# M and the whole last pass moved behind the last block, with x added on GpSimd

**Trace summary.** How to read it: one execution, slowest core, us unless ns; L and a number is a source line. 1 busy time by engine, 2 the same in 40 slices (tenths; PEclk the granted TensorE clock), 3 DMA queues, 4 the chain that set the end, 5 groups by cost and what they waited for, 6 DMA issues and landing times.

```text
span 1126.2 us, 24183 instructions; the slowest of 8 cores (1120.4 to 1126.2 us)
## 1 busy us (share of the span) xinstructions
PE 1098.4 (98%) x8392; PEld 710.1 (63%) x8392; DVE 628.3 (56%) x1080; ACT 300.8 (27%) x713; POOL 135.3 (12%) x164
## 2 busy tenths in 40 slices
PE   5998999999999999999999999999999999999998
PEld 3444466667777667777767667776555555556664
DVE  4571087686867443444444353443776676693645
ACT  2340022434343321212121222323222222221221
POOL 2666340120000000000000100000000000000000
PEclk8998999999999999999999999999999999999999
DMA  8998861675444535323445512103456455542011
GB/s 274 320 333 275 274 222 41 232 223 190 150 153 159 132 118 167 64 77 132 152 140 164 110 67 85 57 11 120 172 197 220 166 205 197 196 169 95 1 54 60
DMA packets 55335, 173.71 MB, mean 154 GB/s; under 512 B 6578, under 2 KB 6706, under 8 KB 54706
## 3 DMA queue, kind: packets, MB, share of 16 engines
q1 hardware_dynamic: 40320, 124.27, 33.9%
q0 software_dynamic: 9856, 30.94, 9.0%
q10 hardware_dynamic: 5042, 16.96, 3.8%
HBM read 135.97 MB, written 40.37 MB: 157 GB/s over the span
## 4 chain that ended last, share of the span: by engine, by line
PE 95%; DVE 2%; issue 1%; DMA 1%; ACT 0%; SPq 0%; DVEq 0%; ACTq 0%
PE PS L581 34%; PE PS L569 34%; PE PS L709 10%; PE PS L549 5%; PE PS L536 4%; PE PS L685 2%; PE PS L507 1%; PE PS L608 1%; PE PS L653 1%; DMA YS<-x 1%; PE PS L527 1%; DVE SMF L988 0%; PE PS L589 0%; DVE CNT L1004 0%; PE PS L666 0%
## 5 line engine op out<-in xcount | busy, mean ns | idle before, releaser
L569 PE MATMUL PS<-XNF,AB 128*128 128x256 bf16 x3584 | 464.0, 273 | 0.0
L581 PE MATMUL PS<-AB,RBH 128*128 128x512 bf16 x1792 | 459.5, 379 | 0.0
L569 PEld LDWEIGHTS PS<-XNF,AB 128*128 128x128 bf16 x3584 | 350.5, 98 | 134.4
L1211 DVE TENSOR_TENSOR RBH<-RBH 128x256 bf16<-128x256 f32 x448 | 197.3, 441 | 354.2 <-ACT RBH L946 351.2
L946 ACT ACTIVATE RBH<-PS 128x256 f32<-128x256 f32 x448 | 172.2, 385 | 653.4 <-PE PS L569 643.7
L581 PEld LDWEIGHTS PS<-AB,RBH 128*128 128x128 bf16 x1792 | 163.1, 97 | 128.2 <-issue 2.9
L1056 DVE SCALAR_TENSOR_TENSOR CNT<-YS,CNT 128x1024 bf16<-128x1024 f32 x104 | 126.6, 1218 | 0.0
L709 PE MATMUL PS<-HR 128*128 128x512 bf16 x512 | 120.6, 379 | 0.0
L709 PEld LDWEIGHTS PS<-HR 128*128 128x128 bf16 x512 | 50.1, 98 | 47.6
L432 POOL DMA_DIRECT2D cnt_scratch<-CNT x22 | 12.0, 545 | 455.2 <-DVE CNT L1056 455.2
L1158 DVE TENSOR_TENSOR HR<-PS,XS 128x512 f32<-128x512 f32 x60 | 41.4, 689 | 29.5 <-PE PS L709 29.5
(11 more groups left out here) (151 smaller groups left out, 635.1 us busy)
## 6 DMA issues: line engine op xcount, KB each, us to landing
X<-x SPq DMA_DIRECT2D x60, 512.0 KB, 3.7
AB<-Wfc SPq DMA_DIRECT2D x32, 512.0 KB, 11.9
out<-X POOLq DMA_DIRECT2D x30, 512.0 KB, 2.9
AB<-Wproj SPq DMA_DIRECT2D x26, 512.0 KB, 11.6
HR<-xn_scratch SPq DMA_DIRECT2D x16, 512.0 KB, 4.6
xtm_scratch<-XT ACTq DMA_DIRECT2D x13, 512.0 KB, 3.1
cnt_scratch<-CNT POOLq DMA_DIRECT2D x26, 256.0 KB, 3.2
HR<-cnt_scratch SPq DMA_DIRECT2D x26, 256.0 KB, 4.5
```

The lines of the kernel that those rows point to most:

```text
L569: ins = pe.matmul(PS[4 + j % 2][:, 0:256], fc_cols(j, c), xnf(b)[:, c * 256:(c + 1) * 256], start=(c == 0), stop=(c == 7))
L581: ins = pe.matmul(PS[2 * t + nh][:], h2[:, t * 128:(t + 1) * 128], AB2[:, j * 1024 + nh * 512:j * 1024 + (nh + 1) * 512], start=(j == 0), ...
L1211: ve.tensor_mul(h2_slot(g), rr, rr).then_inc(sem["sqr"], 1)
```

**Starting point.**

- time, lowest and median of 3 runs: 1126.22 us, 1270.99 us
- the profiled execution's own time: 1127.75 us
- its span on the slowest core: 1126.2 us (all cores 1120.4 to 1126.2)
- granted TensorE clock, all cores: 0.992 to 0.996
- PE busy, share of the span: 1098.4 us, 98%
- DVE busy: 628.3 us, 56%
- ACT busy: 300.8 us, 27%
- POOL busy: 135.3 us, 12%
- moved by DMA: 173.71 MB, mean 154 GB/s
- chain that ended last: PE 95%, DVE 2%

**Computes.**

```python
xn = layernorm(x)                        # 4096 x 1024 per core
mixed_q = xn @ Wq + bq;  mixed_k = xn @ Wk + bk
q_w = softmax over tokens of (mixed_q @ Wqa + bqa) / 8
pooled_q = sum over tokens of q_w * mixed_q          # one row
k_w = softmax over tokens of ((mixed_k * pooled_q) @ Wka + bka) / 8
pooled_k = sum over tokens of k_w * mixed_k * pooled_q  # one row
s = (pooled_k * mixed_q) @ Wt + bt + mixed_q
h = relu(xn @ W_fc.T) ** 2               # 4096 hidden units
y = h @ W_proj.T
spikes = five steps of a leaky neuron fed with y; count / 5
out = x + s * silu(count / 5)
```

**Modification.** All of M and all 64 half tiles of the last pass now stand behind the last `ymm`, in a stage of their own. In the last block, as segments of W_fc in AB1 have had their last use, AB1 takes the scaled Wt (PKW), four slots of xn blocks and eight of x tiles; counts go to four slots in XNF, gates to four. M is made in 16 units of 512 columns, with the bias column ahead. Finals rotate over four PSUM banks. All counts go through `cnt_scratch`, those of the last block too, and GpSimd adds x for tiles 0 to 30 and stores them. The indicator tiles and the count sums on TensorE are gone.

```diff
-M0 = SK0 + 60
-FB = M0 + 39
+WT0 = NG - NJ + 6
+NXF, NXN, NCR, NGT, NFB = 8, 4, 4, 4, 4
 def load_final_x(sp, t):             # SyncE
+    if t < NXF:
+        sp.wait_ge(sem["hmm"], segment_free(4 + t // 2))
+    else:
+        sp.wait_ge(sem[f"so{t % NXF}"], 16 * (t // NXF))
+    sp.dma_start(final_x(t), x_d[t * 128:(t + 1) * 128, :]).then_inc(sem[f"xf{t % NXF}"], 16)
+for t in range(4, NT):
+    load_final_cnt(sp, t)
+    if t % 2 == 0 and t // 2 + 2 < NB:
+        load_final_xn(sp, t // 2 + 2)
+    if t + 4 < NT:
+        load_final_x(sp, t + 4)
 # GpSimd
+def final_add(t):
+    po.wait_ge(sem["fmul"], 2 * t + 2)
+    po.wait_ge(sem[f"xf{t % NXF}"], 16 * (t // NXF + 1))
+    po.tensor_tensor(final_x(t), gate(t), final_x(t), ALU.add).then_inc(sem["fadd"], 1)
 def out_store(t):
     po.wait_ge(sem["fadd"], t + 1)
-    po.dma_start(out_d[t * 128:(t + 1) * 128, :], x_slot(t)).then_inc(sem[f"so{t % 2}"], 16)
+    po.dma_start(out_d[t * 128:(t + 1) * 128, :], final_x(t)).then_inc(sem[f"so{t % NXF}"], 16)
 # TensorE
-if g in M_AT:
-    m_unit(M_AT[g])
-if g in FINAL_AT:
-    final(FINAL_AT[g])
 for g in range(NG - LAG, NG):
     ymm(g)
-final(60)
-final(61)
-final(62)
-count_sum(30)
-count_sum(31)
-final(63)
+m_bias()
+for u in range(16):
+    if u == 8:
+        bias_row()
+    m_unit(u)
+for k in range(2 * NT):
+    final(k)
 # VectorE
+def final_sum(k):
+    ve.tensor_add(FT[:, half], PS[k % NFB][:], CB[:, half]).then_inc(sem["fsum"], 1)
 def final_mul(k):
     g = gate(t)[:, half]
     ve.tensor_mul(g, FT[:, half], g).then_inc(sem["fmul"], 1)
-def final_add(t):
-    ve.tensor_add(x_slot(t), gate(t), x_slot(t)).then_inc(sem["fadd"], 1)
+bias_diag()
+for i in range(10):
+    spike(NB - 1, i)
+final_sum(0)
+for k in range(1, 2 * NT):
+    final_sum(k)
+    final_mul(k - 1)
+last_add(0)
+final_mul(2 * NT - 1)
+last_add(1)
```

More of the change, by code:

```diff
@@ L33 @@
 LAG = 3
-DIRECT = 26
 NSTG = 8
@@ L55, in prep_slot @@
     return 88 + 8 * (m - 4)
[L58 to L61, removed]
 WQA0 = 78
@@ L93 @@
 KSC_AT = {KSC0 + 2 * m: m for m in range(NB)}
-M_AT = {M0 + u: u for u in range(36)}
-FINAL_AT = {final_slot(k): k for k in range(60)}
-SILU_AT = {final_slot(2 * t) - (2 if t < 28 else 3): t for t in range(30)}
+SCALE_AT = {WT0 + 6 * eb + i: (eb, i) for eb in range(4) for i in range(4)}
 DMA_SEMS = (["li", "lc"] + [f"x{i}" for i in range(8)] + [f"w{i}" for i in range(NSTG)] + [f"v{i}" for i in range(3)]
@@ L100 @@
             + [f"lp{i}" for i in range(6)]
-            + ["st_cnt0", "st_cnt1", "xf0", "xf1", "cr0", "cr1", "lx0", "lx1", "so0", "so1", "sot"])
+            + ["st_cnt0", "st_cnt1"] + [f"xf{i}" for i in range(NXF)] + [f"so{i}" for i in range(NXF)]
+            + [f"cr{i}" for i in range(NCR)] + [f"lx{i}" for i in range(NXN)] + ["sot"])
 ENG_SEMS = ["wcast", "bias", "bn", "rstd", "norm", "tr", "trev", "trev_d", "xcp", "wqc", "qsc", "qsev", "ksc", "ksev", "pool",
-            "hmm", "relu", "sqr", "ymm", "y0", "yev_a", "yev_d", "spk", "pkw", "pkh", "ccol", "cdg", "mmu", "mev", "cbm", "cbev", "pet", "dvt", "act",
-            "crow", "ind", "csum", "tsilu", "tmul", "tadd", "fmm", "fsum", "fsilu", "fmul", "fadd"]
+            "hmm", "relu", "sqr", "ymm", "y0", "yev_a", "yev_d", "spk", "pkw", "pkh", "ccol", "cdg", "mmu", "mev", "cbm", "cbev", "mbias", "cce", "pet", "dvt", "act",
+            "tadd", "fmm", "fsum", "fsilu", "fmul", "fadd"]
 def counts(names):
@@ L211, in build_nc @@
         CB = XS[:]
[L212 to L218, removed]
+        FT = YS[:, 0:1024]
+        PKW = AB1[:, 0:8192]
+        PKW512 = PKW.rearrange("p (b f e) -> p f b e", b=4, f=CH)
         XTM = [XT[:, 0:1024], XT[:, 1024:2048], XNP[:, 0:1024], XNP[:, 1024:2048],
@@ L282, in stat, with final_x, segment_free @@
             return LNS[:, (gt % 2) * 16 + i:(gt % 2) * 16 + i + n]
-        def pkw_slot(eb):
-            return XT if eb % 2 == 0 else XNP
         def final_xn(m):
-            return HR[:, (m % 2) * 2048:(m % 2) * 2048 + 2048]
+            return AB1[:, 8192 + (m % NXN) * 2048:8192 + (m % NXN) * 2048 + 2048]
+        def final_x(t):
+            o = 16384 + (t % NXF) * 2048
+            return AB1[:, o:o + 2048].bitcast(F32)
         def final_cnt(t):
-            return HR[:, 4096 + (t % 2) * 1024:4096 + (t % 2) * 1024 + 1024]
+            return XNF[:, (t % NCR) * 1024:(t % NCR) * 1024 + 1024]
         def gate(t):
-            return (XT if t % 2 == 0 else XNP)[:].bitcast(F32)
+            return (XT[:].bitcast(F32), XNP[:].bitcast(F32), X[:, 0:1024], X[:, 1024:2048])[t % NGT]
+        def segment_free(jj):
+            return NC - NJ + 4 * jj + 4
         def sync_prog(sp):
@@ L382, in sync_prog @@
                     sp.dma_start(kxn(m), xn_d[m]).then_inc(sem[f"lk{m % 2}"], 16)
-                if g in (M0 - 9, M0 + 0, M0 + 9, M0 + 18):
-                    eb = (g - M0 + 9) // 9
+                if g in (WT0 - 5, WT0 + 5, WT0 + 11, WT0 + 17):
+                    eb = (g - WT0 + 5) // 6
                     if eb == 0:
@@ L389, in sync_prog @@
                     sp.dma_start(X[:], Wt_d[eb]).then_inc(sem["lwt"], 16)
[L390 to L417, removed]
+                if g == NG - NJ + 14:
+                    load_final_xn(sp, 0)
+                    load_final_cnt(sp, 0)
+                    load_final_cnt(sp, 1)
+                    load_final_xn(sp, 1)
@@ new lines, in sync_prog @@
+                if g == NG - NJ + 18:
+                    load_final_xn(sp, 2)
+                    load_final_xn(sp, 3)
+                if g in (NG - NJ + 21, NG - NJ + 24, NG - NJ + 28, NG - NJ + 31):
+                    i = (g - NG + NJ - 21 + 1) // 3
+                    load_final_x(sp, 2 * i)
+                    load_final_x(sp, 2 * i + 1)
+            load_final_cnt(sp, 2)
+            load_final_cnt(sp, 3)
+            for t in range(4, NT):
[4 more added lines that the diff above has]
+                    load_final_x(sp, t + 4)
@@ new lines, in sync_prog, with load_final_xn @@
+            for nh in range(2):
+                sp.wait_ge(sem["tadd"], nh + 1)
+                sp.dma_start(out_d[31 * 128:32 * 128, nh * 512:(nh + 1) * 512],
+                             final_x(31)[:, nh * 512:(nh + 1) * 512]).then_inc(sem["sot"], 16)
+            sp.wait_ge(sem["sot"], 32)
+        def load_final_xn(sp, m):
+            if m < NXN:
+                sp.wait_ge(sem["hmm"], segment_free(2 + m // 2))
+            else:
+                sp.wait_ge(sem["fmm"], 4 * (m - NXN + 1))
+            sp.dma_start(final_xn(m), xn_d[m]).then_inc(sem[f"lx{m % NXN}"], 16)
@@ new lines, in load_final_cnt, with load_final_x @@
+        def load_final_cnt(sp, t):
+            if t < 2:
+                sp.wait_ge(sem["hmm"], NC - NJ)
+            elif t < NCR:
+                sp.wait_ge(sem["hmm"], NC)
+            else:
+                sp.wait_ge(sem["fsilu"], t - NCR + 1)
+            sp.wait_ge(sem[f"st_cnt{t % 2}"], 16 * max(t // 2 + 1, 2))
+            sp.dma_start(final_cnt(t), cnt_d[t]).then_inc(sem[f"cr{t % NCR}"], 16)
+        def load_final_x(sp, t):
+            if t < NXF:
+                sp.wait_ge(sem["hmm"], segment_free(4 + t // 2))
+            else:
+                sp.wait_ge(sem[f"so{t % NXF}"], 16 * (t // NXF))
+            sp.dma_start(final_x(t), x_d[t * 128:(t + 1) * 128, :]).then_inc(sem[f"xf{t % NXF}"], 16)
@@ L483, in pool_prog @@
                     first_cnt_store(CNT1_AT[g])
-                if 3 <= b <= DIRECT // 2 and j in (16, 26):
+                if 3 <= b and j in (16, 26):
                     cnt_store(b - 1, (j - 16) // 10)
[L486 to L489, removed]
+            cnt_store(NB - 1, 0)
+            cnt_store(NB - 1, 1)
+            for t in range(NT - 1):
+                final_add(t)
+                out_store(t)
+            for i in range(NXF):
+                po.wait_ge(sem[f"so{i}"], 16 * ((NT - 2 - i) // NXF + 1))
         def pe_prog(pe):
@@ L670, in project, with m_bias @@
                     ins.then_inc(sem["pet"], 1)
+            def m_bias():
+                pe.wait_ge(sem["pkw"], 32)
+                pe.wait_ge(sem["pkh"], 8)
+                for e in range(CH):
+                    for fc in range(CH):
+                        w = (e // 2) * 2048 + fc * 256 + (e % 2) * 128
+                        ins = pe.matmul(PS[5][:, e:e + 1], PKW[:, w:w + 128], BCB[:, fc:fc + 1],
+                                        start=(fc == 0), stop=(fc == 7))
+                ins.then_inc(sem["mbias"], 1)
             def m_unit(u):
-                eb, i = u // 9, u % 9
-                if i == 0:
-                    pe.wait_ge(sem["pkw"], 8 * (eb + 1))
+                e2, i = u // CH, u % CH
                 if u >= 2:
                     pe.wait_ge(sem["mev"], u - 1)
[L678 to L693, removed]
+                for fc in range(CH):
+                    w = fc * 1024 + i * 128
+                    ins = pe.matmul(PS[6 + u % 2][:], HR[:, w:w + 128], PKW512[:, fc, 2 * e2:2 * e2 + 2, :],
```

(181 more changed lines are left out.)

**Outcome.** The edit cost 4.3% of the run time.

The changed kernel takes 1175.36 us (median of 9 runs) against 1127.35 us for the kernel before (10 runs); the ratio is 1.043, 95% interval 1.0416 to 1.0444, so it is slower by 48 us. The median of 1270.99 us given at first comes from three executions, two of which fell in a state with a lower granted clock; the medians given here count such executions in, the ratios leave them out.

A forecast was written before the change was run, and what follows sets the result against it. TensorE alone gave 1122 us (1005.8 + 110.7, plus some 5); GpSimd's add excluding VectorE's products gave 1154, transfers 1140. These were not summed further: the forecast was 1150 us, range 1124 to 1178.

The forecast's parts named there:

- TensorE's work only moves: Blocks to last stage: sixty finals leave the blocks, 103.8 us, so these end at 1005.8 us; TensorE alone gives 1122 us.
- GpSimd's add takes 2.4 us: Last stage, GpSimd: the add reads two f32 operands of 1024; the one-operand cast took 1.19 us, hence 2.4 us.
- a VectorE operation with two operands is slowed beside GpSimd: VectorE: its two-operand op from SBUF took 0.93 us early on, where GpSimd's casts run, against 0.69 us later.
- a tile costs 4.5 us if product and add can't run together: Last stage, per tile: 2.4 + 3 x 0.69 = 4.5 us; 32 tiles take 143 us, end near 1154.
- the term of the transfers: Last stage, queues: x, counts, xn and output, 43 MB at 333 GB/s, take 129 us, end near 1140.
- how the two sums join: Last stage's end: 1154 us if product and add exclude each other, 1140 us by transfers; the forecast was 1150 us.
- The term for the ends: Behind the last final: some 5 us for the last sum, product, add and store.
- The way in which the time would have stayed at 1122 us: Last stage: add and products overlap and queues carry 390 GB/s, so TensorE's 110.7 us hold; time 1122 us.

**Why the prediction was right on the direction and short on the size.**

The change made the kernel 48 us slower (1175.36 against 1127.35 us) because the last pass, alone behind the blocks, has 3.46 us of TensorE work a tile (a tile is 128 tokens by 1024 columns, two finals) and two other bounds above that. First, GpSimd's add of x and VectorE's product shut each other out, which makes a tile 4.50 us. Second, a tile moves 1.57 MB in the steady part, through queues that carry 310 to 325 GB/s when full, an estimate of 4.8 to 5.1 us. Measured, a tile took 4.91 us, 30 x 1.45 = 43.5 us over TensorE's pace. With the product reading PSUM instead of SBUF alone, the kernel took 1169.66 us; with x loaded for eight tiles only, 1166.56 us; with both, 1136.63 us. So together they carry 39 of the 48 us, and either alone keeps nearly all of it.

- That TensorE's work only moves, and the stage starts near 1005.8 us: right. The first final started at 1006.62 us, and M's matmuls took 28.6 us. Before, the finals had been spread between the blocks' matmuls over more than 300 us, with VectorE at 72 to 75% and the queues at 0.55 busy from 800 to 1000 us, under a full TensorE.
- That GpSimd's add takes 2.4 us, estimated from its cast: right, 2.34 us.
- That a VectorE operation with two operands is slowed beside GpSimd, read from 0.93 us early on against 0.69 later: the two figures were not of one kind. The 0.93 us was a square with both operands in SBUF, the 0.69 us a sum with one operand from PSUM. The product itself, both operands in SBUF and GpSimd without arithmetic, took 0.69 us in the kernel before, so the reading held all the same.
- That a tile costs 4.5 us if product and add can't run together: right, 4.50 us in the first nine intervals of the changed kernel, and in all 30 when x for 16 more tiles was loaded ahead of the stage. The product behind an add took 2.40 us, and with PSUM as its source 0.68 us inside an add. The Trainium skill, "SBUF — State Buffer", "Who interferes with whom", says that a VectorE instruction with two SBUF inputs contends with a GpSimd instruction that reads SBUF, and one with at most one such input outside the 2-port modes does not; this trace agrees on both counts, 2.40 us and 0.68 us.
- The step that failed first is the term of the transfers, 43 MB at 333 GB/s, 129 us from the stage's start, end near 1140. The bytes were right, 42.9 MB, and the rate nearly: with the product reading PSUM the queues ran at 324 GB/s for 105 us. But they are not full from end to end. In the changed kernel they moved nothing from 1006 to 1012 us. In the kernel with the product from PSUM it was 203 GB/s from 1012 to 1035 us and 155 GB/s over the last 27 us, since a load waits until an earlier tile has freed its buffer, and the last stores until their adds are done. That kernel, with the transfers as its bound, took 1169.66 us and not 1140: the bound that the prediction had as the smaller was not the smaller. The Trainium skill, "HBM Reference", "Specifications (TRN2)", gives about 358 GB/s per core when both cores of a pair stream; mixed loads and stores on eight cores stayed 10% below over these 105 us, though single stretches of 10 us reached 358.
- The second step that failed is how the two sums join. The prediction took 1154 us by exclusion and 1140 us by transfers, and set 1150 between them. They add in part. The exclusion holds the first ten tiles, for which the loads come in time; then the bytes set the pace, counts come late and adds are up to 7.8 us apart, 5.08 us on average over 21 intervals and 12.3 us in all above the 4.50 us pace. A tile that is held up by a late count isn't made good later, as the exclusion allows no faster pace than 4.50.
- The term for the ends was mis-sized too. The prediction had 32 tiles and 5 us behind them. Measured: 6.8 us from the first final to the first add, 30 intervals, and 13.4 us from the last add's start to the end; together 20.2 us, where 2 x 4.47 + 5 = 13.9 us had been set. With 0.8 us for the later start, 0.9 for 4.50 against 4.47 us, 12.3 and 6.3, the 1154 us become the 1174.1 us of the span. The same term is most of why the kernel with x loaded for eight tiles only, which the exclusion alone held, took 1166.56 us and not 1154.
- The way in which the time would have stayed at 1122 us, add and product overlapping and queues carrying 390 GB/s, did not come: neither of its two conditions held over the stage. With both bounds taken away, TensorE did run without a gap through the window looked at.

**What to carry to other kernels.**

Here, work hung between the matmuls of a full TensorE cost its own matmuls and nothing more; put together in a stage of its own, it must be priced again on each engine and on the queues, per tile, against TensorE's time per tile. Bytes per tile over the rate of full queues is the price that counts: the stage's total over that rate leaves out that the queues are not full at either end. Where two bounds lie above it, take away each and then both: two edits that gave back 0.4 and 0.7 of 4.3 points alone gave back 3.4 together, and either result by itself would have cleared its cause. Before handing an elementwise add to GpSimd, look whether VectorE's neighbouring instructions read two operands from SBUF, and whether one of them can come from PSUM.

**What the runs showed of the hardware that was not expected.**

Behind the last arithmetic the kernel before ends quickly, the new stage does not. VectorE's last operation in the kernel before, and then in the one after:

```profile
1123.06 0.69 DVE L1293 TENSOR_TENSOR X<-XNP,X 128x512 f32<-128x512 f32 x1 [0.17 <-DVE XNP L1287]
```

```profile
1165.24 0.69 DVE L1158 TENSOR_TENSOR AB<-X,AB 128x512 f32<-128x512 f32 x1 [0.17 <-DVE X L1152]
```

From there to the end of the span it is 1126.2 - 1123.75 = 2.4 us before and 1174.1 - 1165.93 = 8.2 us after. The last output store lands 2.4 us after its issue at 1166.0 us, so some 5.7 us pass with no transfer and no busy engine. In the kernel with both bounds taken away (product from PSUM, x loaded for eight tiles only) it is 9.4 us from VectorE's last operation (1126.13 us) to the end. What GpSimd or its queue does there was not tried; that both have stores from GpSimd's queue within their last 11 us, and the kernel before has its last such store 30 us ahead of the end, is all that the traces show.

The exclusion also reached the last add on VectorE, which reads two operands from SBUF. In the kernel with both bounds taken away it took 3.19 us beside GpSimd's last add, and its other half 0.69 us once that was done. By the trace it had started 0.27 us ahead of GpSimd's add, which still took its usual 2.35 us, and it ended 0.57 us after it; so the one that seems to start first need not be the one that goes first:

```profile
1121.41 3.19 DVE L1161 TENSOR_TENSOR AB<-X,AB 128x512 f32<-128x512 f32 x1 [0.24 <-DVE X L1154]
1121.68 2.35 POOL L453 TENSOR_TENSOR AB<-X,AB 128x1024 f32<-128x1024 f32 x1
...
1125.44 0.69 DVE L1161 TENSOR_TENSOR AB<-X,AB 128x512 f32<-128x512 f32 x1 [0.24 <-DVE X L1154]
```
